# A decoder's first weights and its first block's bias rows sent from ScalarE's DMA queue, and those bias products moved ahead of the first transpose

**Trace summary.** One profiled execution on the slowest core, in us unless ns is written; L12 is line 12 of the kernel. 1 busy time (PEld: TensorE's weight loads), 2 busy tenths in 40 slices (PEclk: granted clock), 3 DMA queues, 4 the chain that ended last, 5 costly groups with the idle time before them and its releaser, 6 DMA issues.

```text
span 317.7 us, 4718 instructions; the slowest of 8 cores (316.5 to 317.7 us)
## 1 busy us (share of the span) xinstructions
PE 266.7 (84%) x1648; PEld 169.8 (53%) x1648; DVE 181.3 (57%) x533; ACT 182.5 (57%) x478; POOL 97.7 (31%) x149
## 2 busy tenths in 40 slices
PE   2987787878877787898899888979997998899886
PEld 2464453655645554345754575446546645754574
DVE  2534636355363533588449745983697378548743
ACT  1243442366665545058665975695679468856862
POOL 1010111101012010169008702950393059007800
PEclk9999999999999999799999999999999999999999
DMA  6999960012333000000005001300310050000000
GB/s 122 307 335 279 334 227 1 2 39 95 132 132 135 0 2 0 0 0 3 1 1 203 0 2 45 155 0 3 119 83 2 0 199 4 0 4 0 0 2 8
DMA packets 4633, 23.65 MB, mean 74 GB/s; under 512 B 897, under 2 KB 1793, under 8 KB 3073
## 3 DMA queue, kind: packets, MB, share of 16 engines
q1 hardware_dynamic: 4610, 23.36, 21.9%
HBM read 23.29 MB, written 0.07 MB: 74 GB/s over the span
## 4 chain that ended last, share of the span: by engine, by line
PE 30%; DVE 22%; POOL 20%; ACT 15%; issue 10%; DMA 1%; SPq 0%; POOLq 0%; DVEq 0%; ACTq 0%
PE ps L441 6%; POOL inv L939 5%; POOL wf L960 5%; PE ps L238 4%; POOL ln_r L908 4%; ACT cc L609 3%; DVE xn L673 3%; ACT dd L609 3%; PE ps L297 3%; PE ps L405 2%; PE ps L232 2%; POOL wf L964 2%; PE ps L302 2%; ACT L520 2%; POOL inv L949 2%
## 5 line engine op out<-in xcount | busy, mean ns | idle before, releaser
L238 PE MATMUL ps<-ident_h 128*128 128x512 bf16 x247 | 69.4, 399 | 2.3 <-ACT cc L609 2.2
L908 POOL TENSOR_TENSOR ln_r<-ln_v,minus_half 128x1 f32<-128x1 f32 x25 | 13.6, 544 | 163.1 <-DVE ln_v L671 163.1
L939 POOL TENSOR_TENSOR inv<-ss,minus_half 128x4 f32<-128x4 f32 x42 | 42.1, 1021 | 1.0
L520 ACT ACT_TABLE_LOAD x29 | 37.2, 1283 | 1.2 <-PEq L1059 0.7
L238 PEld LDWEIGHTS ps<-ident_h 128*128 128x128 bf16 x247 | 22.8, 104 | 24.2 <-issue 4.0
L441 PE MATMUL ps<-pt,w 128*128 128x128 f32 x192 | 25.2, 279 | 0.0
L396 PE MATMUL ps<-wvo,xs 128*128 128x512 f32 x48 | 23.6, 593 | 0.0
L441 PEld LDWEIGHTS ps<-pt,w 128*128 128x128 f32 x192 | 23.2, 191 | 0.2
L821 DVE TENSOR_TENSOR wf<-ps,tabs 128x512 f32<-128x512 f32 x36 | 23.0, 679 | 0.0
L232 PE MATMUL ps<-cst,xn 128*128 128x128 f32 x25 | 8.4, 337 | 16.2 <-DVE xn L673 11.5
L386 PE MATMUL ps<-w,xs 128*128 128x512 f32 x36 | 19.6, 627 | 2.0 <-DVE wf L810 2.0
(11 more groups left out here) (183 smaller groups left out, 552.2 us busy)
## 6 DMA issues: line engine op xcount, KB each, us to landing
w<-in_w_dram SPq DMA_DIRECT2D x6, 1557.0 KB, 8.5
wf<-in_wf_dram SPq DMA_DIRECT2D x6, 1024.0 KB, 6.3
w<-in_w_dram SPq DMA_DIRECT2D x7, 768.0 KB, 15.5
w<-in_w_dram SPq DMA_DIRECT2D x1, 576.0 KB, 7.5
qks<-in_qk_scale_dram SPq DMA_DIRECT2D x1, 384.0 KB, 20.5
cst<-in_consts_dram SPq DMA_DIRECT2D x1, 320.0 KB, 8.1
w<-in_w_dram SPq DMA_DIRECT2D x1, 192.0 KB, 4.1
tok<-in_x_dram SPq DMA_DIRECT2D x1, 64.0 KB, 2.0
```

The source lines that it names most:

```text
L238: pe.matmul(ps[bank][:, :].rearrange("p (h t) -> p h t", h=4), ident_h[:, :], ident_h[:, :].unsqueeze(1).to_broadcast([128, 4, 128]), star ...
L520: act.activation(scratch[:, fetched[0]:fetched[0] + 1], scratch[:, 0:1], func)
L908: pool.tensor_tensor(ln_r[:, :], ln_v[:, :], minus_half[:, :], ALU.pow).then_inc(sem("ln_rstd"), 1)
L939: pool.tensor_tensor(inv3[t][:, h], ss3[t][:, h], minus_half[:, :].to_broadcast([128, 4]), ALU.pow)\
```

**Starting point.**

- time, median of 3: 319.2 us
- the profiled execution: 319.46 us, span 317.7 us on its slowest core
- spans of the 8 cores: 316.5 to 317.7 us
- TensorE matmul, busy: 266.7 us (84%)
- VectorE, ScalarE, GpSimd, busy: 181.3, 182.5, 97.7 us
- chain that ended last, by engine: PE 30%, DVE 22%, POOL 20%, ACT 15%
- first product of block 0 starts: 7.21 us
- bias products of block 1, four passes, later on: 0.71 us

**Computes.**

```python
x = x + attn(_layernorm(x))             # 8 blocks of linear attention and FFN
x = x + xattn(_layernorm(x), ctx, ctx)  # gated cross-attention
x = x + ffn(_layernorm(x))              # 6 layers of windowed attention and FFN

# attn, one of 8 blocks
residual = x
Q = fmap(x @ Wq[i] + bq[i])             # fmap(t) = elu(t) + 1
K = fmap(x @ Wk[i] + bk[i])
value = x @ Wv[i] + bv[i]
KV = jnp.einsum('nsh,nsh->nh', K, value)
Ksum = jnp.sum(K, axis=1)
Z = 1.0 / (Q * Ksum[:, None, :] + EPS_ATTN)
attn_out = gelu((Q * KV[:, None, :] * Z) @ Wo[i] + bo[i])
x = _ln(attn_out + residual, ln1_s[i], ln1_b[i])
x = _ln(gelu(gelu(x @ W1[i] + b1[i]) @ W2[i] + b2[i]) + x, ln2_s[i], ln2_b[i])
```

**Patch.** Three of the first loads go to ScalarE's queue: block 0's key, query and value weights (192 KB), a load of its own for the four bias rows of block 0 (2 KB, columns 0 to RB of `rows`), and the rest of block 0's weights (576 KB). SyncE's load of `rows` now begins at column RB. TensorE waits for the small load and makes block 0's bias products before the transpose; the wait for the other bias rows stands ahead of block 1's bias products.

```diff
         def _(sp):
             sp.dma_start(tok[:, :], A["x"]).then_inc(sem("x_in"), 16)
             sp.dma_start(ident, A["consts"][:, C_IDENT:C_IDENT + 128]).then_inc(sem("ident_in"), 16)
-            sp.dma_start(w1[:, 0, 0:W_O], A["w1"][0][:, 0:W_O]).then_inc(sem("w1_kqv_in"), 16)
-            sp.dma_start(rows[:, :], A["rows"]).then_inc(sem("rows_in"), 16)
+            sp.dma_start(rows[:, RB:], A["rows"][:, RB:]).then_inc(sem("rows_in"), 16)
             sp.dma_start(par1[:, :, :], A["par1"].rearrange("p (n c) -> p n c", n=BLOCKS)).then_inc(sem("par_in"), 16)
-            sp.dma_start(w1[:, 0, W_O:], A["w1"][0][:, W_O:]).then_inc(sem("w1_in0"), 16)
             sp.dma_start(cst[:, 128:], A["consts"][:, 128:]).then_inc(sem("const_in"), 16)
...
                 last.then_inc(sem("f_ps"), 1)
+                if n == 0:
+                    pe.wait_ge(sem("rows_in"), 16)
                 if n + 1 < BLOCKS:
                     column_biases(n + 1)
                 fold(n, 2, FILL_LN)
                 turn_norm(ln_block(n, 1))
 
+            pe.wait_ge(sem("rows0_in"), 16)
+            pe.wait_ge(sem("consts_made"), 1)
+            column_biases(0)
             pe.wait_ge(sem("ident_in"), 16)
             turn_norm(LN_IN)
-            pe.wait_ge(sem("rows_in"), 16)
             pe.wait_ge(sem("consts_made"), 2)
-            column_biases(0)
             for n in range(BLOCKS):
                 attn_block(n)
...
+            act.dma_start(w1[:, 0, 0:W_O], A["w1"][0][:, 0:W_O]).then_inc(sem("w1_kqv_in"), 16)
+            act.dma_start(rows[:, 0:RB], A["rows"][:, 0:RB]).then_inc(sem("rows0_in"), 16)
+            act.dma_start(w1[:, 0, W_O:], A["w1"][0][:, W_O:]).then_inc(sem("w1_in0"), 16)
             act.wait_ge(sem("scratch_made"), 1)
             fetch_table(ACT.Exp)
             act.wait_ge(sem("par_in"), 16)
```

**After the run.** New time over old: 1.0076, so slower.

The changed kernel takes 322.38 us (median of 9 runs, 319.77 to 323.13) against 319.5 us before (median of 9, 319.17 to 320.57). The ratio is 1.0076 (the means are 321.93 and 319.50 us), with a 95% interval of 1.0046 to 1.0107: slower by about 2.4 us. The first product of block 0 does start earlier, but VectorE's first operation on it doesn't on average, and on some cores TensorE stays at half speed 5 us longer.

What follows compares the result with a forecast made beforehand. The prediction took the load of all bias rows to bound block 0's first product. 1.8 us won less 0.6 given back made 1.2 us, less 0.1 for fillers: 318.1 us, range 317.2 to 319.0.

Steps and rivals of the forecast that it cites:

- Step 1: Ahead of block 0's first key product: about 1.8 us between the copy and that product are owed to loading all bias rows.
- the new start of 6.1 us: Block 0's first product, at 7.28 us in the chain before, was forecast to start at about 6.1 us.
- The half microsecond given back at the transpose: Block 0's transpose comes about half a microsecond late, behind bias products ending near 5.2 us; 0.6 us given back in the sum.
- Step 2: After block 0's first product: one chain of dependent work, so nearly all of the 1.2 us should reach the end.
- Step 3: TensorE's speed: nothing was added to the gain for an earlier rise.
- The rival named: Start: 192 KB delay input and identity by 2 us or more; about 320 us; slower by over 0.2% got 0.07.
- The size of the gain: Whole kernel: 1.2 us, with 0.1 us taken off for filler products of fixed number; 318.1 us, 0.3% less than before.

**Why the prediction was wrong.**

The main cause of the measured loss: TensorE ran out of work for 1 to 2 us while it was still at half speed, and on some cores it then stayed at half speed until about 21 us. With four more fillers in that place (products that nobody reads, issued only to keep TensorE busy) the changed kernel took 319.74 us instead of 322.38. The late load that opened the gap also took away the gain.

**Step 1, the bias rows bound the start: right, but the new start of 6.1 us was hit partly by luck.** The prediction said that about 1.8 us between the copy and block 0's first product were owed to the load of all bias rows. Measured on the slowest cores, in the same view: from 7.21 to 6.11 us; on average over 8 cores from 7.55 to 6.47 us. The 2 KB and the 192 KB were in time. The half microsecond given back at the transpose was put down to bias products that end near 5.2 us. They ended at 4.76 us; the transpose waited for VectorE's normalised input, as the input took 2.5 us to land instead of 2.0.

**Step 2, "what follows in block 0 is one chain of dependent work, so nearly all of that should reach the end": this failed.** The sum had no term for the other loads that block 0 waits for. VectorE needs the 36 KB of parameter columns before its first operation. In the kernel before they were there and stood in no wait. The change sends 576 KB on the second queue 0.3 us ahead of them, and they took 7.4 us from issue instead of 4.2 on the slowest core. VectorE idled 3.48 us, until they landed, and started at 9.44 us instead of 8.55; over 8 cores the start was 8.87 us on average against 8.89, so the whole gain was gone. With the 576 KB put back on the first queue, behind the parameters, it was 7.53 us and the kernel took 318.62 us, 0.22% less than before. In the Trainium skill, page "DMA: Bandwidth & Descriptors", sections "Issuing engines are not separate DMA queues" and "Queues, rings and completion order", loads started by different engines run on the same 16 DMA engines and interleave, each DMA engine taking turns between the queues. The traces agree that a second queue is no separate path: sent first thing on it, the 576 KB raised the input's landing from 2.0 to 5.2 us on the slowest core, and to 3.7 us on average.

**Step 3, nothing was counted for TensorE's speed: this failed, and it is the main cause of the measured loss.** The sum added nothing for an earlier rise, and did not consider a later one. While VectorE waits for the parameters, TensorE runs out of its five fillers and idles ahead of block 0's output product (1.81 and 1.97 us on two cores) at a time when it is still at half speed. On some cores the clock then rises at about 21 us, where it had risen by about 16 us before. There the feed-forward part of block 0 takes 4.64 us instead of 2.71, that core ends 1.9 us later, and the slowest of 8 cores sets the time: in 9 runs of the changed kernel 15 of 72 core spans were over 319.4 us, spread over 7 of the runs. The numbers that show the cause: with four more fillers in that gap, and the loads as late as ever, the changed kernel took 319.74 us, a ratio of 1.0009 instead of 1.0076. With four fillers fewer in the kernel before, no load moved, it took 322.60 us, a ratio of 1.0099. So of the 0.76% lost, about 0.7 hang on the idle TensorE, and with more fillers the late parameters leave the kernel about where it was instead of 0.22% ahead. The split is rough, as the added fillers also brought the rise forward on cores that were not late. That TensorE's work begins about a microsecond earlier is not the cause: it does so too in the kernel with the 576 KB put back, where none of 72 spans was over 317.6 us. In the Trainium skill, "TensorE: Matmul & The Clock Gate" says in its section "What's actually happening" that the moment of the switch varies from run to run, by plus or minus half a microsecond. The traces agree that it varies, but here from core to core of one execution and by some 5 us: 5 of 8 cores with the same idle of 1.65 us were late and 3 were not.

**The rival named was the wrong one.** It had the 192 KB delaying the input by 2 us, and it put the time at about 320 us. The input's norm started 0.85 us later on average over 8 cores (2.76 to 3.61 us); with the 576 KB put back and the 192 KB left where the change has them, the kernel is faster than before.

**The size of the gain was too high as well.** 1.2 us less 0.1 was forecast. With the 576 KB put back, VectorE starts 1.36 us earlier on average, but the time falls only 0.7 us. Between these two traces the mean span of the cores does fall by about as much (317.2 to 315.9 us); over all runs compared it falls 1.0 us (316.9 to 316.0). The slowest core, which sets the time, gains less, 0.8 us (317.6 to 316.8). The slowest core of either trace was one whose seven fillers ahead of the norm's transpose ran at half speed: it took 3.20 us from ScalarE's function to the norm's copy, where a core whose clock had risen took 2.77. That this spread between cores makes up the rest of the missing half microsecond was not tested.

**What to carry to other kernels.**

Before a load is moved to a second queue, list every load that the first stage waits for, not only the one in the chain: the small ones with slack are the ones that it overtakes. Keep the small ones ahead of the large ones in time, and then look at the first reader of the large load: with the parameters ahead of the 576 KB on the second queue, the large load landed late for the output product and the kernel took 320.51 us. The order that paid here left the 576 KB on the first queue, behind the parameters (318.62 us). And a wait that opens early in a kernel while TensorE is still at half speed can cost more than its length: fillers must cover the wait as it is on the slowest core, and the slowest core has to be looked for over several runs, as one trace may show the mildest.

**What the runs showed of the hardware.**

With an idle stretch of 1.65 us that began at 9.9 to 10.9 us, TensorE stayed at half speed until about 21 us on 5 of 8 cores, and on three of those until 24.5 us or later. What decides which core is hit was not found; over all traces it was only cores whose speed had not risen before they idled (7 of 22), and none of 10 that idled after the rise. There an idle stretch of 1.46 us left the speed up, and stretches of 2.38, 2.51 and 2.97 us on three cores of the changed kernel put it back to half (seven fillers then took 2.81 to 3.08 us against 1.67), but it was up again by about 17 us. The granted clock in the profile can read 1.00 while products take twice their time (2.08 us for eight against 1.16), so durations are the safer reading. A second queue did not shield a load from the first: 36 KB took 5.5 to 7.6 us to land beside 576 KB on the other queue, 3.3 to 5.1 us with the same 576 KB behind it on its own.
